# Filler products into the score banks in TensorE's last waits, in a two-attention block with a retrieval layer on eight cores

**Trace summary.** How to read it: one execution, slowest core, us unless ns; L and a number is a source line. 1 busy time by engine, 2 the same in 40 slices (tenths; PEclk the granted TensorE clock), 3 DMA queues, 4 the chain that set the end, 5 groups by cost and what they waited for, 6 DMA issues and landing times.

```text
span 490.7 us, 13533 instructions; the slowest of 8 cores (483.3 to 490.7 us)
## 1 busy us (share of the span) xinstructions
PE 443.1 (90%) x5495; PEld 360.4 (73%) x5495; DVE 363.3 (74%) x765; ACT 300.2 (61%) x616; POOL 146.9 (30%) x248
## 2 busy tenths in 40 slices
PE   5889999999998998899979999999989988987495
PEld 3578777687777876788769877887779856965393
DVE  5778999887887689868887599958985887654321
ACT  1146565597638845696659755784759556845253
POOL 0541623521624033602360134403343314010301
PEclk9788999999999999999999999999999999997589
DMA  7670101000201100002001010010000000000000
GB/s 183 206 236 23 33 3 45 2 1 3 77 1 33 44 13 2 1 2 67 23 2 33 13 46 1 1 46 23 2 1 12 3 13 1 2 2 1 23 0 32
DMA packets 11550, 15.46 MB, mean 32 GB/s; under 512 B 1376, under 2 KB 9952, under 8 KB 11232
## 3 DMA queue, kind: packets, MB, share of 16 engines
q1 hardware_dynamic: 11488, 14.60, 9.9%
HBM read 12.50 MB, written 2.10 MB: 30 GB/s over the span
## 4 chain that ended last, share of the span: by engine, by line
PE 54%; DVE 10%; issue 9%; ACT 7%; POOL 3%; DMA 1%; DVEq 0%; POOLq 0%; SPq 0%; ACTq 0%
PE sc L384 9%; PE A L409 4%; PE A L354 4%; PE A L402 3%; PE C L354 3%; PE A L356 3%; PE A L355 3%; PE A L350 3%; PE C L356 3%; PE C L355 3%; PE B L354 2%; PE B L402 2%; PE sc L394 2%; PE B L356 2%; PE B L355 2%
## 5 line engine op out<-in xcount | busy, mean ns | idle before, releaser
L828 DVE TENSOR_REDUCE z_c<-sc 128x8 f32<-128x1024 f32 x32 | 38.2, 1218 | 3.5 <-PE sc L384 3.5
L828 DVE TENSOR_REDUCE z_s<-sc 128x8 f32<-128x1024 f32 x32 | 38.4, 1214 | 2.3 <-PE sc L371 2.1
L1253 ACT ACTIVATE pt_c<-sc 128x1024 f32<-128x1024 f32 x32 | 31.6, 1020 | 12.7 <-PE sc L394 12.4
L384 PE MATMUL sc<-pads_c,parts_c 32*128 32x256 f32 x768 | 32.1, 297 | 7.3 <-DVE pads_c L823 3.2
L1500 POOL TENSOR_TENSOR rstd<-bmv,eps_t 128x1 f32<-128x1 f32 x48 | 10.1, 210 | 90.9 <-DVE bmv L937 54.2
L384 PEld LDWEIGHTS sc<-pads_c,parts_c 32*128 32x128 f32 x768 | 25.8, 188 | 13.8 <-ACT zt_c L1232 3.9
L1253 ACT ACTIVATE pt_s<-sc 128x1024 f32<-128x1024 f32 x32 | 31.4, 1023 | 3.4 <-PE sc L371 3.1
L384 PE MATMUL sc<-pads_s,parts_s 32*128 32x256 f32 x768 | 31.4, 293 | 0.7 <-ACT pads_s L1239 0.5
L1502 POOL TENSOR_TENSOR rstd<-rstd,mhalf 128x1 f32<-128x1 f32 x48 | 29.8, 622 | 3.8
L1505 POOL TENSOR_TENSOR o_out<-fpre,hid_x 128x256 f32<-128x256 f32 x16 | 11.9, 747 | 59.6 <-ACT fpre L1371 59.6
L384 PEld LDWEIGHTS sc<-pads_s,parts_s 32*128 32x128 f32 x768 | 24.9, 184 | 6.4 <-issue 3.2
(11 more groups left out here) (309 smaller groups left out, 1483.9 us busy)
## 6 DMA issues: line engine op xcount, KB each, us to landing
xt_f<-in_x_t SPq DMA_DIRECT2D x16, 128.0 KB, 3.4
rows_in<-in_x SPq DMA_DIRECT2D x16, 128.0 KB, 2.5
rows_in<-in_ctx_t SPq DMA_DIRECT2D x16, 128.0 KB, 2.5
out<-o_out SPq DMA_DIRECT2D x16, 128.0 KB, 1.9
cw_x2b<-in_w_f SPq DMA_DIRECT2D x1, 1024.0 KB, 7.4
hid_x<-in_w_f SPq DMA_DIRECT2D x1, 1024.0 KB, 9.9
pt_c<-in_w_c SPq DMA_DIRECT2D x1, 768.0 KB, 9.5
bias_rows<-in_rows SPq DMA_DIRECT2D x1, 768.0 KB, 11.1
```

The lines of the kernel that those rows point to most:

```text
L384: mm = pe.matmul(sc[:, r, j * E:(j + 1) * E], part(c, t)[rows, a, j * P:(j + 1) * P], pad(c, t)[rows, b, j, :, :].rearrange("p a q -> p (a ...
L828: return dve.tensor_reduce(z[c][:, :].rearrange("p (r b) -> p r b", r=G)[:, 2 * h:2 * h + 2, 0:G], sc[:, 2 * h:2 * h + 2, :].rearrange("p ...
L1253: return act.activation(pt[c][:, 2 * half:2 * half + 2, :, :].rearrange("p r g q -> p r (g q)"), sc[:, 2 * half:2 * half + 2, :], ACT.Exp)
```

**Old kernel.**

- time, median of 3 (lowest to highest): 495.65 us (494.26 to 495.73)
- time of the profiled execution: 492.52 us
- its span, slowest core (core 4): 490.7 us
- spans of cores 0 to 7: 487.4, 490.4, 485.8, 483.3, 490.7, 486.0, 486.3, 488.6 us
- mean granted TensorE clock of cores 0 to 7: 0.968, 0.974, 0.974, 0.973, 0.965, 0.973, 0.968, 0.970
- busy share of core 4: TensorE products 90%, VectorE 74%, ScalarE 61%, GpSimd 30%
- core 1, granted clock from 464.8 to 468.0 us, and from 468.0 to 478.0 us: 0.50, 1.00

**Computes.**

```python
def _attn(q, k, v, causal):
    s = jnp.einsum('blhd,bmhd->bhlm', q, k)
    if causal: s = jnp.where(mask, s, -jnp.inf)
    return jnp.einsum('bhlm,bmhd->blhd', jax.nn.softmax(s, axis=-1), v)

# x, y: (128, 128, 256) f32; 16 heads of 16; feed-forward width 1024
h = _ln(x, ln1_g, ln1_b);  q, k, v = h @ sa_wq + sa_bq, h @ sa_wk + sa_bk, h @ sa_wv + sa_bv
x = x + (_attn(rope(q * scale), rope(k), v, causal=True) @ sa_wo + sa_bo)
h = _ln(x, ln2_g, ln2_b);  q, k, v = h @ ca_wq + ca_bq, y @ ca_wk + ca_bk, y @ ca_wv + ca_bv
x = x + (_attn(rope(q * scale), rope(k), v, causal=False) @ ca_wo + ca_bo)
h = _ln(x, ln3_g, ln3_b)
x = x + (jax.nn.gelu(h @ fc1_w + fc1_b) @ fc2_w + fc2_b)
# last layer: rows of x attend to rows of the context y
ti = jax.nn.softmax(jnp.einsum('bsd,btd->bst', x, y), axis=-1) @ y
out = jnp.tanh(jnp.concatenate([x, ti], -1) @ trans_W + trans_b) + x
```

**Modification.** A helper `warm_end(count)` issues `count` products of 128 by 128 by 512 into the first score bank; nothing reads them. It is called with 8 behind `pvc1_(15)`, with 11 behind `trfa_(13)`, with 3 behind `trx3_(15)`, with 2 behind `f2b_(15)`, and three times with 1 between the steps of the last layer: 27 products in all. No step changes its place. In the middle of the list one wait, on `qp_s` reaching 8, is added ahead of `p2s_(7)`, which already waited for `zt_s` reaching 8; ScalarE's list has `qp_s_(7)` directly ahead of `zt_s_(7)`. The other lines of the diff are the same list wrapped at other places.

```diff
@@ -344,6 +344,11 @@
+            def warm_end(count):
+
+                for _ in range(count):
+                    pe.matmul(sc[:, 0, :], w_hi["sqk"][:, 0, 0:P], w_hi["sqk"][:, 0, :], start=True, stop=True, skip_group_check=True)
...
@@ -615,37 +620,37 @@
-            f2b_(4); pe.wait_ge(s["zt_s"], 8); pe.wait_ge(s["maxc0"], 7); p2s_(7); f2a_(5); pe.wait_ge(s["hlb"], 6)
...
+            f2b_(4); pe.wait_ge(s["zt_s"], 8); pe.wait_ge(s["qp_s"], 8); pe.wait_ge(s["maxc0"], 7); p2s_(7); f2a_(5)
...
@@ -697,12 +702,14 @@
-            pe.wait_ge(s["expc1"], 16); pvc1_(15); pe.wait_ge(s["norm_c"], 16); y_c_(15); trx3_(14); trfa_(13)
-            pe.wait_ge(s["h3_lo"], 15); trx3_(15); f1a_(14); f1a_(15); f1b_(14); pe.wait_ge(s["gela"], 15); f1b_(15)
-            f2a_(14); pe.wait_ge(s["hlb"], 15); f2b_(14); fy0_(13); fy_(13); f2a_(15); pe.wait_ge(s["hlb"], 16)
-            f2b_(15); pe.wait_ge(s["ftan"], 14); pe.wait_ge(s["x3"], 15); trf_(14); pe.wait_ge(s["x3"], 16)
-            trf_(15); pe.wait_ge(s["x3t"], 15); fs_(14); fy0_(14); pe.wait_ge(s["x3t"], 16); fs_(15); trfa_(14)
-            pe.wait_ge(s["fatt_t"], 15); fy_(14); fy0_(15); trfa_(15); pe.wait_ge(s["fatt_t"], 16); fy_(15)
+            pe.wait_ge(s["expc1"], 16); pvc1_(15); warm_end(8); pe.wait_ge(s["norm_c"], 16); y_c_(15); trx3_(14)
+            trfa_(13); warm_end(11); pe.wait_ge(s["h3_lo"], 15); trx3_(15); warm_end(3); f1a_(14); f1a_(15)
+            f1b_(14); pe.wait_ge(s["gela"], 15); f1b_(15); f2a_(14); pe.wait_ge(s["hlb"], 15); f2b_(14); fy0_(13)
+            fy_(13); f2a_(15); pe.wait_ge(s["hlb"], 16); f2b_(15); warm_end(2); pe.wait_ge(s["ftan"], 14)
+            pe.wait_ge(s["x3"], 15); trf_(14); pe.wait_ge(s["x3"], 16); trf_(15); pe.wait_ge(s["x3t"], 15); fs_(14)
+            fy0_(14); warm_end(1); pe.wait_ge(s["x3t"], 16); fs_(15); trfa_(14); warm_end(1)
+            pe.wait_ge(s["fatt_t"], 15); fy_(14); fy0_(15); trfa_(15); warm_end(1); pe.wait_ge(s["fatt_t"], 16)
+            fy_(15)
```

More of the change, by code:

```diff
@@ L617, in _ @@
             pe.wait_ge(s["gela"], 5); f1b_(5); pe.wait_ge(s["gelb"], 5); trzs_(7); f2a_(4); pe.wait_ge(s["hlb"], 5)
-            f2b_(4); pe.wait_ge(s["zt_s"], 8); pe.wait_ge(s["maxc0"], 7); p2s_(7); f2a_(5); pe.wait_ge(s["hlb"], 6)
-            f2b_(5); trzc_(6); pvs0_(7); pe.wait_ge(s["x3"], 5); trf_(4); pe.wait_ge(s["exps1"], 8); pvs1_(7)
-            pe.wait_ge(s["zt_c"], 7); trs_(8); pe.wait_ge(s["x3t"], 5); fs_(4); p2c_(6); pe.wait_ge(s["ot_s"], 8)
-            fy0_(4); pe.wait_ge(s["l_s"], 9); trfa_(4); y_s_(7); pe.wait_ge(s["fatt_t"], 5); fy_(4)
@@ L622, in _ @@
[L622 to L646, removed]
@@ L647, in _ @@
-            pe.wait_ge(s["maxc1"], 10); trzc_(9); trs_(11); pe.wait_ge(s["zt_c"], 10); p2c_(9)
-            pe.wait_ge(s["ot_s"], 11); vcw_(11); y_s_(10); pe.wait_ge(s["l_s"], 12); pvc0_(9)
+            f2b_(4); pe.wait_ge(s["zt_s"], 8); pe.wait_ge(s["qp_s"], 8); pe.wait_ge(s["maxc0"], 7); p2s_(7); f2a_(5)
+            pe.wait_ge(s["hlb"], 6); f2b_(5); trzc_(6); pvs0_(7); pe.wait_ge(s["x3"], 5); trf_(4)
+            pe.wait_ge(s["exps1"], 8); pvs1_(7); pe.wait_ge(s["zt_c"], 7); trs_(8); pe.wait_ge(s["x3t"], 5); fs_(4)
@@ new lines, in _ @@
+            p2c_(6); pe.wait_ge(s["ot_s"], 8); fy0_(4); pe.wait_ge(s["l_s"], 9); trfa_(4); y_s_(7)
+            pe.wait_ge(s["fatt_t"], 5); fy_(4); pe.wait_ge(s["ct_lo"], 9); vcw_(8); pe.wait_ge(s["x1"], 8); pvc0_(6)
+            pe.wait_ge(s["expc1"], 7); pvc1_(6); pe.wait_ge(s["ftan"], 5); trx2_(7); p1s_(8)
+            pe.wait_ge(s["ot_c"], 7); trf_(5); pe.wait_ge(s["x2t_lo"], 8); vs_(9); pe.wait_ge(s["x3t"], 6); fs_(5)
+            qc_(7); pe.wait_ge(s["v_s"], 10); qk_(9); pe.wait_ge(s["fexp"], 6); trzs_(8); pe.wait_ge(s["tqc"], 8)
@@ new lines, in _ @@
+            kvc_(8); pe.wait_ge(s["addqc"], 8); trc_(7); pe.wait_ge(s["zt_s"], 9); p2s_(8); pe.wait_ge(s["l_c"], 8)
+            trfa_(5); pe.wait_ge(s["v_c"], 9); y_c_(6); fy0_(5); pe.wait_ge(s["exps1"], 9); p1c_(7)
+            pe.wait_ge(s["fatt_t"], 6); fy_(5); pvs0_(8); pvs1_(8); pe.wait_ge(s["ct_lo"], 10)
+            pe.wait_ge(s["ftan"], 6); vcw_(9); pe.wait_ge(s["maxc0"], 8); trzc_(7); pe.wait_ge(s["zt_c"], 8)
+            p2c_(7); y_s_(8); pvc0_(7); trx2_(8); pe.wait_ge(s["expc1"], 8); pvc1_(7); pe.wait_ge(s["cw"], 10)
@@ new lines, in _ @@
+            trs_(9); pe.wait_ge(s["x2t_lo"], 9); vs_(10); pe.wait_ge(s["ot_c"], 8); qc_(8); pe.wait_ge(s["v_s"], 11)
+            pe.wait_ge(s["norm_c"], 8); y_c_(7); pe.wait_ge(s["l_s"], 10); trx3_(6); pe.wait_ge(s["tqc"], 9)
+            qk_(10); pe.wait_ge(s["x2"], 8); kvc_(9); pe.wait_ge(s["h3_lo"], 7); trx3_(7); p1s_(9)
+            pe.wait_ge(s["addkc"], 9); trc_(8); f1a_(6); pe.wait_ge(s["v_c"], 10); f1a_(7); pe.wait_ge(s["l_c"], 9)
+            f1b_(6); pe.wait_ge(s["kh_c"], 9); pe.wait_ge(s["maxs1"], 10); p1c_(8); pe.wait_ge(s["gela"], 7)
@@ new lines, in _ @@
+            f1b_(7); pe.wait_ge(s["gelb"], 7); trzs_(9); f2a_(6); pe.wait_ge(s["hlb"], 7); f2b_(6)
+            pe.wait_ge(s["zt_s"], 10); pe.wait_ge(s["maxc1"], 9); p2s_(9); f2a_(7); pe.wait_ge(s["hlb"], 8); f2b_(7)
+            trzc_(8); pvs0_(9); pe.wait_ge(s["x3"], 7); trf_(6); pe.wait_ge(s["exps1"], 10); pvs1_(9)
+            pe.wait_ge(s["zt_c"], 9); trs_(10); pe.wait_ge(s["x3t"], 7); fs_(6); p2c_(8); pe.wait_ge(s["fexp"], 7)
+            fy0_(6); trfa_(6); pe.wait_ge(s["l_s"], 11); vcw_(10); pe.wait_ge(s["fatt_t"], 7); fy_(6); y_s_(9)
@@ new lines, in _ @@
+            pe.wait_ge(s["cw"], 11); trf_(7); pe.wait_ge(s["ftan"], 7); pvc0_(8); pvc1_(8); trx2_(9)
+            pe.wait_ge(s["x3t"], 8); kvc_(10); pe.wait_ge(s["x2t_lo"], 10); fs_(7); qc_(9); p1s_(10)
+            pe.wait_ge(s["tqc"], 10); vs_(11); pe.wait_ge(s["fexp"], 8); y_c_(8); pe.wait_ge(s["v_s"], 12); qk_(11)
+            pe.wait_ge(s["x2"], 9); trzs_(10); pe.wait_ge(s["addqc"], 10); trc_(9); pe.wait_ge(s["zt_s"], 11)
+            p2s_(10); pe.wait_ge(s["tqk"], 12); kvc_(11); pe.wait_ge(s["l_c"], 10); trfa_(7)
@@ L649, in _ @@
+            pe.wait_ge(s["exps1"], 11); p1c_(9); fy0_(7); pe.wait_ge(s["fatt_t"], 8); fy_(7); pvs0_(10); pvs1_(10)
+            pe.wait_ge(s["ftan"], 8); pe.wait_ge(s["maxc1"], 10); trzc_(9); trs_(11); pe.wait_ge(s["zt_c"], 10)
+            p2c_(9); pe.wait_ge(s["ot_s"], 11); vcw_(11); y_s_(10); pe.wait_ge(s["l_s"], 12); pvc0_(9)
             pe.wait_ge(s["expc1"], 10); pvc1_(9); pe.wait_ge(s["x1"], 11); vs_(12); trx2_(10)
```

**After the run.** New time over old: 0.9938, so faster.

The changed kernel takes 491.85 us, the median of 20 executions, where the kernel before takes 495.69 us in as many. The ratio is 0.9938, with a 95% interval of 0.9915 to 0.9962: 0.6% faster, about 3.1 us. (Executions in which one die ran visibly slower are left out of the ratio; they are why the two medians stand somewhat further apart.) The prediction was 493.3 us, 2.35 us under the time before.

The account below looks back on a forecast made before the run. It took the end's chain to be bound by TensorE working at half clock behind its waits. The slowest core's 2.0 us, with slightly more for the timed executions, made 2.3 us off: 493.3 us, range 491.2 to 495.2.

Parts of the forecast that it names:

- What the end costs at half clock: Behind the last weighted values, core 4: 1.0 us on the projection, 0.25 on transposes, 2.6 on feed-forward products, 3.8 in all.
- That the fillers fit the waits: In three end waits at full clock: eight take 1.9 of 2.20 us, eleven 2.6 of 3.23, three 0.7 of 0.99.
- That the fillers keep the clock: Behind the last weighted values: the condition that fillers hold TensorE's clock, on which core 4's gain of 3.8 us rests.
- That the five late fillers and the added wait do nothing: Five fillers behind the feed-forward layer, in short full-clock waits, and a mid-list wait already met: no effect expected.
- How much reaches the time of the slowest core: At the kernel's end: slowest core near 488.7 us, 2.0 us earlier; timed executions slightly more, 2.3 us in all.
- The way to the other side: In the end waits: fillers starting at half clock take 0.43 us each, outlast two by 1.2 and 1.5: 497.8 us; slower 0.07.

**Why the prediction was right.**

The main cause of the 0.6% is TensorE's clock at the end of the list. Before, TensorE idled for 2.2, 3.2 to 3.5 and 1.0 us behind the last tile's weighted values, and the clock fell to 0.50 (1.2 GHz) 3.0 to 3.2 us behind their start on three cores and 6.2 to 6.4 us behind it on five, so work on the path to the end ran at half speed: the end, from those weighted values to the last product, took 33.3 to 33.4 us on the three and 31.2 to 31.3 us on the five. With fillers in the waits the granted clock was 1.00 throughout and the same stretch took 29.6 to 29.7 us on all eight cores. The mechanism of the prediction held; its size for the slowest core came out low, and the risk it named did not come.

- **What the end costs at half clock, term by term.** The prediction said, for the slowest core of the profiled execution: 1.0 us on the projection, 0.25 on the last transposes, 2.6 on 27 of the 96 feed-forward products, 3.8 in all. Measured between the same points on that core and after the change: 0.92 us up to the last transposes, 0.25 more up to the feed-forward layer, 2.5 from there to the last product, 3.7 us in all (33.3 against 29.6). For a core that had kept its clock until behind the projection it said 1.7 us, and it was 1.6 (31.2 against 29.6).
- **That the fillers fit the waits.** The estimate was 0.24 us for each filler at full clock. The trace has starts from 461.1 to 463.5 us for eleven, 0.24 us apart, and 0.17, 1.02 and 0.30 us of the three waits left. The projection starts 3.28 or 3.29 us behind the start of the weighted values, both before and after. The Trainium skill, page "TensorE: Matmul & The Clock Gate", Part 1 (section "Wait — 56ns, not 53.3ns?"), gives 215.7 ns from start to start for a 512-column product at full clock; the trace shows about 0.24 us here, and by either figure all three groups fit.
- **That the fillers keep the clock.** This was the condition of the sum, and it held on all eight cores. With the 27 fillers cut from 512 to 32 columns no core reached 29.6 us (31.1 us on six, 33.4 on two), and the time was not told apart from that of the kernel before (ratio 0.9980, 0.9959 to 1.0002). So it is the work in the waits, not the instructions. The same page of the Trainium skill says, in the same part (section "What's actually happening"), that activity releases the throttle and that half rate is the idle state; this contrast agrees with it.
- **That the five late fillers and the added wait do nothing.** With these alone the kernel took as long as before (ratio 1.0004, 0.9977 to 1.0031).
- **How much reaches the time of the slowest core.** The prediction took 2.0 us from the one profiled execution, since its second slowest core was of the better kind (31.2 us), and added 0.3 us, a guess that no row carries, for executions with more half clock: 2.3 us. It was about 3.1 us, with 1.9 to 4.2 inside the interval, so 2.3 is not excluded, but this term came out on the low side. A core gains 3.7 or 1.6 us by its kind, and which core is the slowest is settled mostly in the first 50 us. The granted clocks of the timed executions say that the slowest core was mostly of the 33 us kind: over 22 executions of the kernel before, timed beside the experiments, its mean clock was 0.964, and over 18 of the changed kernel 0.977 (those that the ratios count). Over some 490 us that is, by my estimate, 13 us less at half clock, where an end of the 33 us kind had 13.6 us at half clock and one of the 31 us kind 6.8. The mean over all eight cores fell less, from 488.7 to 486.1 us in the same executions, 2.6 us; the mean end fell by 2.4 us in the profiled ones.
- **The way to the other side.** The prediction feared fillers that start at half clock, take 0.43 us each and outlast two waits by 1.2 and 1.5 us, to 497.8 us (added to the 495.65 us before, the two give 498.3; what was taken off isn't said). For the first eight the reading was off: before the change the clock was 1.00 at 454.3 us, where they would have started on core 4, and fell some 2 us later. For the eleven, the run with the first eight and the last five left out tests it, as five cores did enter the next wait at half clock: the eleven there took 3.13 to 3.31 us and not 4.7, the clock came back among them and nothing was pushed back. The end took 30.6 us on those cores, and the kernel was faster than before (ratio 0.9958, 0.9934 to 0.9983). So "without bringing the clock back" was the false part: the fillers that were to suffer from the low clock were, with the projection and transposes ahead of them, the work that ended it.

The parts of the gain: the first eight fillers alone took away the 33 us case (31.1 to 31.8 us on all cores, ratio 0.9965, 0.9944 to 0.9986); the eleven and three alone took away all but the projection's 0.95 us (29.6 us on three cores, 30.6 on five). Each is worth something alone. The lengths of the end give the larger part to those directly ahead of the long dense stretch; the two ratios don't tell them apart.

**What to carry to other kernels.**

At the end of a pipelined kernel, where no other tile fills TensorE's waits, read the granted clock beside the waits: the cost lies mostly not in the idle time but in the dense products behind it, here 27 or fewer of 96 feed-forward products, 0.21 us apart in place of 0.12. Products that nobody reads, into a bank that is free, sized to stay within each wait at full clock (0.24 us for 512 columns here), win that back; with 32 columns they did not, and those ahead of the longest dense stretch were worth most. Judge such a change by the length of the changed stretch on every core, not by the span of one profiled execution: with the fillers in, the stretch agreed within 0.1 us on all cores, while its start wandered by 8 us, all of it from the first 50 us of the program.

**What the runs showed of the hardware that was not expected.**

- **The clock falls late.** With the first eight fillers alone the clock of one core stayed at 1.00 through 4.4 us in which TensorE worked for 0.85 us and the 1.4 us behind them in which it worked for 0.41, and was at 0.54 over the 3.7 us after that, which TensorE worked through without a gap. Here the wait was paid for by what came behind it, though its own first product still ran at full clock.
- **The weight load follows the clock too.** With narrow fillers, eleven loads of 128 by 128 took a median of 192 ns at full clock on one core and 333 ns at half clock on another, and the eleven fillers together 1.38 us and 2.51 us.
- **The two kinds of core.** The same program, with the same waits to 0.01 us (2.20 or 2.21 us ahead of the projection), had three of its eight cores at half clock in the projection and five at full; with the first eight fillers left out, and with none of the first 22, it was five and four. What foretells it is when an earlier stretch of half clock ended. On these 24 cores the clock came back to full 0.46 to 0.72 us ahead of the start of the last weighted values on the 12 whose projection ran at full clock, and 0.06 to 0.44 us ahead of it on the 12 whose projection ran at half. So the later it came back, the sooner behind the weighted values it fell. Below are the last microseconds ahead of them in the kernel before, on core 0 (half) and core 1 (full): TensorE is busy throughout in both, and the mean clock (0.64 and 0.82) says when it came back. This is a match in the traces, and no run moved that moment on purpose.

```profile
448.87:449.87 1.00, 1.00 (x4) 0.49 (x2) 0.49 (x2) 0.49 (x1) 0.00 (x0) 0.64 0.00 0
454.01:455.01 1.00, 1.00 (x4) 0.55 (x3) 0.32 (x1) 0.83 (x1) 0.00 (x0) 0.82 0.00 0
```

- **A stretch at half clock that the change leaves alone.** Ahead of the last weighted values every core of both kernels runs at half clock for 7 to 10 us: core 1 before had a mean of 0.53 from 444.0 to 455.0 us, with TensorE busy for 8.55 of the 11 us, and core 2 after had 0.50 from 445.6 to 455.8 us, busy for 7.67 of 10.2. What fillers would bring there was not tried.
